# Down stage of a fused layer: third tile's product kept in its bank, first pair split over two engines, last pair's sums on VectorE

**Profile.** How to read it: one execution, slowest core, us unless ns; L and a number is a source line. 1 busy time by engine, 2 the same in 40 slices (tenths; PEclk the granted TensorE clock), 3 DMA queues, 4 the chain that set the end, 5 groups by cost and what they waited for, 6 DMA issues and landing times.

```text
span 946.4 us, 15338 instructions
## 1 busy us (share of the span) xinstructions
PE 870.6 (92%) x5195; PEld 619.2 (65%) x5195; DVE 653.4 (69%) x1669; ACT 470.9 (50%) x880; POOL 253.2 (27%) x223
## 2 busy tenths in 40 slices
PE   5899999999999999999999999999989997767886
PEld 4667777777777777777767676767666664333453
DVE  3565767676767576767676757676667866888697
ACT  2445353535454545444444454544435337777782
POOL 2222221212121222122221212122131013665054
PEclk9989999999999999999999999999987999999999
DMA  8200110101000001010100010000110000000033
GB/s 218 59 1 1 27 27 2 26 2 26 0 25 0 25 0 25 0 25 0 25 0 25 1 25 7 19 3 0 48 53 1 1 1 1 1 0 1 1 115 116
DMA packets 18852, 22.05 MB, mean 23 GB/s; under 512 B 3733, under 2 KB 15238, under 8 KB 18822
## 3 DMA queue, kind: packets, MB, share of 16 engines
q1 hardware_dynamic: 18822, 21.66, 8.2%
HBM read 16.20 MB, written 5.46 MB: 23 GB/s over the span
## 4 chain that ended last, share of the span: by engine, by line
PE 78%; POOL 6%; DVE 5%; issue 4%; ACT 4%; SPq 1%; DMA 1%; DVEq 0%; ACTq 0%; POOLq 0%
PE bank L802 13%; PE bank L791 12%; PE bank L683 10%; PE bank L710 9%; PE bank L638 6%; POOL wts L1536 4%; PE bank L624 3%; PE bank L662 3%; PE bank L778 3%; PE bank L749 3%; PE bank L763 3%; PE bank L829 2%; PE bank L632 2%; PE bank L669 1%; PE bank L699 1%
## 5 line engine op out<-in xcount | busy, mean ns | idle before, releaser
L1498 POOL TENSOR_TENSOR arena<-arena,poolc 128x3 f32<-128x3 f32 (+1 forms) x48 | 49.5, 1032 | 439.4 <-DVE arena L1202 439.4
L802 PE MATMUL bank<-wts,arena 128*128 128x256 f32 (+1 forms) x576 | 127.7, 379 | 0.0
L683 PE MATMUL bank<-arena,wts 128*128 128x333 f32 x384 | 120.0, 445 | 0.0
L802 PEld LDWEIGHTS bank<-wts,arena 128*128 128x128 f32 (+1 forms) x576 | 101.0, 176 | 24.0
L791 PE MATMUL bank<-arena,wts 128*128 128x333 f32 x384 | 112.6, 447 | 1.1 <-ACT arena L1031 0.2
L791 PEld LDWEIGHTS bank<-arena,wts 128*128 128x128 f32 x384 | 71.4, 189 | 39.6 <-ACT arena L1031 7.7
L710 PE MATMUL bank<-wts,arena 128*128 128x256 f32 x384 | 91.3, 387 | 0.0
L683 PEld LDWEIGHTS bank<-arena,wts 128*128 128x128 f32 x384 | 70.7, 190 | 26.2 <-DVE arena L1275 0.2
L710 PEld LDWEIGHTS bank<-wts,arena 128*128 128x128 f32 x384 | 72.6, 193 | 17.9 <-issue 7.9
L1351 DVE TENSOR_TENSOR h<-bank,arena 128x256 f32 (+3 forms) x48 | 17.3, 416 | 78.9 <-PE bank L802 78.9
L1038 ACT ACTIVATE arena<-bank,b1c 128x333 f32<-128x333 f32 x96 | 49.6, 534 | 35.4 <-PE bank L791 35.3
(11 more groups left out here) (187 smaller groups left out, 1704.0 us busy)
## 6 DMA issues: line engine op xcount, KB each, us to landing
arena<-in_x SPq DMA_DIRECT2D x32, 256.0 KB, 3.5
out<-wts SPq DMA_DIRECT2D x16, 256.0 KB
wts<-in_W SPq DMA_DIRECT2D x2, 768.0 KB, 5.6
arena<-in_txt SPq DMA_DIRECT2D x16, 77.0 KB
out<-wts SPq DMA_DIRECT2D x16, 77.0 KB
arena<-in_w_down SPq DMA_DIRECT2D x1, 704.0 KB, 5.3
arena<-in_w_gate SPq DMA_DIRECT2D x1, 640.0 KB, 4.1
arena<-in_w_up SPq DMA_DIRECT2D x1, 640.0 KB, 6.3
```

Source lines behind the costliest of these rows:

```text
L683: last = mm(bk[b][:, 0:T], W[:, k, m * P:(m + 1) * P], w.xn[:, k, 0:T], start=(k == 0), stop=(k == KC - 1))
L802: last = mm(bk[2 - t][0:n, 0:D], w.hid[:, k, t0:t0 + n], W2[:, k, :], start=(k == 0), stop=(k == MC - 1), skip_group_check=True)
L1498: g.tensor_tensor(w.rs[:, 0, 0:n], w.pw[:, 0, 0:n], poolc[:, 0:n], ALU.pow).then_inc(sem_r, 1)
```

**Timings so far.**

| | us |
|---|---|
| median of 3 runs | 952.38 (949.47 to 952.59) |
| the profiled execution's own time | 948.16 |
| its span in the profile | 946.4 |
| PE / DVE / ACT / POOL busy in the span | 870.6 / 653.4 / 470.9 / 253.2 |
| window of one pair, 923.6 to 930.0: PE / DVE / ACT / POOL busy | 5.43 / 6.29 / 3.89 / 3.37 |
| granted TensorE clock in that window; in 937.0 to 946.4 | 1.00; 0.80 |
| mean of one in the down stage: text product L1454, image product L1455, text sum L1459 (VectorE) | 0.406, 0.674, 0.616 |
| mean of one: take off L1442, clip L1446 (VectorE); image sum L1544 (GpSimd) | 1.194, 1.860, 1.566 |
| text sum L1459, clip L1446 and image sum L1544 at their shortest | 0.41, 1.20, 1.26 |
| first clip L1446, start and length; the pair's first product on TensorE, start | 889.16, 1.20; 892.24 |
| end of the clip of pair 2 (L1446, from 900.32) | 902.40 |

**Task.**

```python
def _act_fake_quant(x, clip_factor):
    scale = jax.nn.sigmoid(clip_factor) * jnp.max(jnp.abs(x)) / QMAX
    return jnp.clip(_ste_round(x / scale), -QMAX - 1.0, QMAX) * scale

def _weight_fake_quant(w):
    scale = jnp.max(jnp.abs(w), axis=1, keepdims=True) / QMAX
    return jnp.clip(_ste_round(w / scale), -QMAX - 1.0, QMAX) * scale
...
    xq = _act_fake_quant(x, clip_x[0])
    gate = jnp.einsum('bsh,ih->bsi', xq, _weight_fake_quant(w_gate))
    up = jnp.einsum('bsh,ih->bsi', xq, _weight_fake_quant(w_up))
    h = _act_fake_quant(jax.nn.silu(gate) * up, clip_down[0])
    return jnp.einsum('bsi,hi->bsh', h, _weight_fake_quant(w_down))
h = _L0_tok_ref(x, ...)
h = jnp.concatenate([h, txt], axis=1)
h = h + _L0_attn_ref(_layernorm(h, axis=-1), ...)
h = h + _L0_ffn_ref(_layernorm(h, axis=-1), ...)
```

**Change tried.** The product of the text tile is written back to its own bank, and the sum reads it there. The first pair's units 5 to 10 are scaled, rounded and clipped on VectorE while ScalarE does units 0 to 4. TensorE's filler has 26 multiplications instead of 44. For the last pair all products stay in their banks, VectorE does all sums, into the buffers that the products of the other pairs use, and the stores take them from there, so that these sums wait for no store. TensorE's use of a bank waits for the text sum instead of the image product; GpSimd's sum waits for the image product and the text sum.

```diff
--- before.py
+++ after.py
@@ -394,6 +394,8 @@
         of_ready = sem("of_ready")
         oe_ready = sem("oe_ready")
         oh_ready = sem("oh_ready")
+        hv_ready = sem("hv_ready")
+        last_ready = sem("last_ready")
         amax_ready = sem("amax_ready")
         across_ready = sem("across_ready")
         x_ready = [sem(f"x_ready{s}") for s in SLOTS]
@@ -541,14 +543,19 @@
             ffn(raw_u[:, 0:FC, :], A["w_up"][0:FC * P, :].rearrange("(a p) b -> p a b", p=P))
             ffn(raw_u[0:FH, FC, :], A["w_up"][FC * P:FF, :])
             ffn(raw_u[FH:P, FC, :], A["w_up"][FC * P:FF, :])
-            with sp.Fori(0, PAIRS) as i:
+            def store(j, b, ob):
+                sp.dma_start(out[bass.ds(j * T, L), :].rearrange("(t p) f -> p t f", p=P),
+                             ob[:, 0:2, :]).then_inc(out_done[b], 16)
+                sp.dma_start(out[bass.ds(j * T + L, TXT), :], ob[0:TXT, 2, :]).then_inc(out_done[b], 16)
+
+            with sp.Fori(0, PAIRS - 1) as i:
                 for b in SLOTS:
-                    j = i * 2 + b
-                    sp.wait_ge(of_ready, j + 3)
-                    ob = outbuf[b]
-                    sp.dma_start(out[bass.ds(j * T, L), :].rearrange("(t p) f -> p t f", p=P),
-                                 ob[:, 0:2, :]).then_inc(out_done[b], 16)
-                    sp.dma_start(out[bass.ds(j * T + L, TXT), :], ob[0:TXT, 2, :]).then_inc(out_done[b], 16)
+                    sp.wait_ge(of_ready, i * 2 + b + 3)
+                    store(i * 2 + b, b, outbuf[b])
+            for b in SLOTS:
+                sp.wait_ge(last_ready, b + 1)
+                sp.wait_ge(oh_ready, B + 3 + b)
+                store(B - 2 + b, b, otmp[b])
             for b in SLOTS:
                 sp.wait_ge(out_done[b], 32 * PAIRS + 32)
 
@@ -884,7 +891,7 @@
             def down(i, par, more):
                 pe.wait_ge(hq_ready, i + 1)
                 for b in SLOTS:
-                    pe.wait_ge(ot_ready, i * 2 + b + 1)
+                    pe.wait_ge(oh_ready, i * 2 + b + 1)
                     for t, (t0, n) in enumerate(TILE):
                         o = PS[4 * par + 2 * b + t // 2][0:n, (t % 2) * D:(t % 2 + 1) * D]
                         for a in range(FC):
@@ -893,7 +900,7 @@
                         last = mm(o, hq[par][rows, NU - 1, t0:t0 + n], wdT[rows, FC, :], start=False, stop=True)
                     last.then_inc(dn_done, 1)
 
-            busy(44)()
+            busy(26)()
             pair_loop(pe, down)
 
 
@@ -1091,7 +1098,6 @@
 
 
             def round_hidden(i, par, more):
-                act.wait_ge(sh_ready, 1)
                 a_(hidden[:, i, 0:NS, :], hidden[:, i, 0:NS, :], ACT.Copy, scale=sc[:, 5:6], bias=MAGIC).then_inc(ha_ready, 1)
                 a_(hidden[:, i, NS:NU, :], hidden[:, i, NS:NU, :], ACT.Copy, scale=sc[:, 5:6], bias=MAGIC).then_inc(hy_ready, 1)
                 act.wait_ge(ha_ready, i + 1)
@@ -1099,7 +1105,15 @@
                 nc.scalar.copy(carry[:], sc[:, 1:2])
                 a_(hq[par][:, 0:NS, :], hidden[:, i, 0:NS, :], ACT.Copy, bias=-MAGIC).then_inc(hb_ready, 1)
 
-            pair_loop(act, round_hidden)
+            act.wait_ge(sh_ready, 1)
+            a_(hidden[:, 0, 0:NS, :], hidden[:, 0, 0:NS, :], ACT.Copy, scale=sc[:, 5:6], bias=MAGIC).then_inc(ha_ready, 1)
+            act.wait_ge(ha_ready, 1)
+            nc.scalar.copy(carry[:], sc[:, 1:2]).then_inc(hy_ready, 1)
+            a_(hq[0][:, 0:NS, :], hidden[:, 0, 0:NS, :], ACT.Copy, bias=-MAGIC).then_inc(hb_ready, 1)
+            with act.Fori(0, PAIRS // 2 - 1) as i:
+                round_hidden(i * 2 + 1, 1, True)
+                round_hidden(i * 2 + 2, 0, True)
+            round_hidden(PAIRS - 1, 1, False)
 
 
         @block.vector
@@ -1445,26 +1459,43 @@
                 dve.wait_ge(hi_ready, i + 1)
                 ts_(hq[par], hq[par], QMAX, -QMAX - 1.0, ALU.min, ALU.max).then_inc(hq_ready, 1)
 
-            def rescale(i, par, b):
+            def first_hidden():
+                part, q = hidden[:, 0, NS:NU, :], hq[0][:, NS:NU, :]
+                dve.wait_ge(sh_ready, 1)
+                ts_(part, part, sc[:, 5:6], MAGIC, ALU.mult, ALU.add).then_inc(hv_ready, 1)
+                dve.wait_ge(hv_ready, 1)
+                ts_(q, part, MAGIC, QMAX, ALU.subtract, ALU.min).then_inc(hi_ready, 1)
+                dve.wait_ge(hi_ready, 1)
+                ts_(q, q, QMAX, -QMAX - 1.0, ALU.min, ALU.max)
+                dve.wait_ge(hb_ready, 1)
+                ts_(hq[0][:, 0:NS, :], hq[0][:, 0:NS, :], QMAX, -QMAX - 1.0, ALU.min, ALU.max).then_inc(hq_ready, 1)
+
+            def rescale(i, par, b, more):
                 j = i * 2 + b
                 dve.wait_ge(dn_done, j + 5)
                 dve.wait_ge(of_ready, j + 1)
-                dve.wait_ge(sh_ready, 1)
                 bank = PS[4 * par + 2 * b:4 * par + 2 * b + 2]
-                tt(otmp[b][0:TXT, 2, :], bank[1][0:TXT, 0:D], sdrow[0:TXT, :], ALU.mult).then_inc(oe_ready, 1)
-                tt(otmp[b][:, 0:2, :], bank[0][:].rearrange("p (a b) -> p a b", a=2),
-                   sdrow[:].unsqueeze(1).to_broadcast([P, 2, D]), ALU.mult).then_inc(ot_ready, 1)
+                two = bank[0][:].rearrange("p (a b) -> p a b", a=2)
+                sd2 = sdrow[:].unsqueeze(1).to_broadcast([P, 2, D])
+                text = bank[1][0:TXT, 0:D]
+                ob = outbuf[b] if more else otmp[b]
+                tt(text, text, sdrow[0:TXT, :], ALU.mult).then_inc(oe_ready, 1)
+                tt(otmp[b][:, 0:2, :] if more else two, two, sd2, ALU.mult).then_inc(ot_ready, 1)
                 dve.wait_ge(oe_ready, j + 1)
-                dve.wait_ge(out_done[b], i * 32 + 32)
-                tt(outbuf[b][0:TXT, 2, :], otmp[b][0:TXT, 2, :], h2[0:TXT, j, 2, :], ALU.add).then_inc(oh_ready, 1)
-
-            clip_hidden(0, 0)
+                if more:
+                    dve.wait_ge(out_done[b], i * 32 + 32)
+                tt(ob[0:TXT, 2, :], text, h2[0:TXT, j, 2, :], ALU.add).then_inc(oh_ready, 1)
+                if not more:
+                    dve.wait_ge(ot_ready, j + 1)
+                    tt(ob[:, 0:2, :], two, h2[:, j, 0:2, :], ALU.add).then_inc(last_ready, 1)
+
+            first_hidden()
 
             def down(i, par, more):
                 if more:
                     clip_hidden(i + 1, 1 - par)
                 for b in SLOTS:
-                    rescale(i, par, b)
+                    rescale(i, par, b, more)
 
             pair_loop(dve, down)
 
@@ -1477,7 +1508,7 @@
 
             for n, start in enumerate((zr_ready, zt_done, xq_ready, of_ready)):
                 g.memset(poolz[:, n:n + 1], 0.0).then_inc(start, 2)
-            for n, start in enumerate((ot_ready, dn_done)):
+            for n, start in enumerate((oh_ready, dn_done)):
                 g.memset(poolz[:, 4 + n:5 + n], 0.0).then_inc(start, 4)
             for b, start in enumerate(out_done):
                 g.memset(poolz[:, 6 + b:7 + b], 0.0).then_inc(start, 32)
@@ -1536,10 +1567,11 @@
                 g.tensor_scalar(zi[b], zy[b], MAGIC, MAGIC, ALU.add, ALU.subtract).then_inc(zr_ready, 1)
                 pool.wait_ge(zr_ready, j + 3)
                 g.tensor_scalar(zi[b], zi[b], QMAX, -QMAX - 1.0, ALU.min, ALU.max).then_inc(zi_ready, 1)
-            with pool.Fori(0, PAIRS) as i:
+            with pool.Fori(0, PAIRS - 1) as i:
                 for b in SLOTS:
                     j = i * 2 + b
-                    pool.wait_ge(oh_ready, j + 1)
+                    pool.wait_ge(ot_ready, j + 1)
+                    pool.wait_ge(oh_ready, j + 5)
                     pool.wait_ge(out_done[b], i * 32 + 32)
                     g.tensor_tensor(outbuf[b][:, 0:2, :], otmp[b][:, 0:2, :], h2[:, j, 0:2, :],
                                     ALU.add).then_inc(of_ready, 1)
```

**After the run.** The kernel now needs 0.85% less time.

The changed kernel took 943.22 us (median of 4 runs, 941.41 to 943.72), the kernel before 950.92 (4 runs, 949.37 to 952.59): a ratio of 0.9915, 95% interval 0.9889 to 0.9941, faster by 7.7 us. The forecast was 946.7, in 944.2 to 949.2.

The account below looks back on a forecast made before the run. The prediction took VectorE to set the down stage's pace, busy 6.29 of 6.40 us in a pair's window. Savings of 2.5 + 1.4 + 1.75 = 5.65 us gave 946.7 us, range 944.2 to 949.2.

Parts of the forecast that it names:

- The start: First pairs of the down stage: split and shorter filler end the clip of pair 2 near 899.9, not 902.4, saving 2.5 us.
- The steady pairs: Down stage after the first pairs: text sum no longer waits for GpSimd, about 0.28 us per pair, 1.4 us over five.
- The end: After the last product: VectorE sums without waiting for a store; final store starts near 942.3 instead of 944.07, saving 1.75 us.
- The way to a slower kernel: Down stage's first pairs: TensorE waits after fewer filler matmuls, clock halves, two pairs take 10.5 us, 955.0 total; slower: chance 0.02.
- the three terms: Down stage savings: 2.5 us to pair 2's clip, 1.4 over five more pairs, 1.75 before the final store; sum 5.65.

**Why the prediction was right in kind and too small.**

The forecast was 946.7 us, 5.65 less than 952.38; measured were 943.22. The main cause of the measured gain is a shorter down stage, taken from TensorE's transpose that opens it (at 882.59 us in the profile before) to the end. With TensorE's filler, the `busy` multiplications, at full clock it fell from 63.81 us to 57.46; with 3.4 us of half clock in the filler from 65.47 to 57.96. That is 6.3 to 7.5 us like for like, and 5.9 to 8.0 if the two kernels meet the clock differently; the time fell by 7.7 us (950.92 to 943.22), in later comparisons by 8.4 and 6.4. Each part was also run by itself: the first pair's split with the shorter filler took 2.50 us off the stage, the text product in its bank 2.10, the last pair's sums on VectorE 1.97.

- **The start was mis-sized; this is the step that failed.** The prediction read from one profile that the 44 filler matmuls took 9.66 us and that the split and a shorter filler would bring the end of the clip of pair 2 forward by 2.5 us. That held where the filler ran at full clock: from the transpose to the end of that clip the change saved 2.78 us (19.81 to 17.03). With half clock in both kernels it saved 3.95 (21.51 to 17.56). In two further profiles of the unchanged kernel the filler took 11.35 and 11.34 us, since the granted clock fell to its lower level, 1.2 GHz, as it began. The first product waits for the filler's last matmul, so the whole stage was 1.7 us longer (65.47 and 65.50 us). With 26 matmuls the same stretch of half clock stretches the filler from 5.78 to 7.46 us, but the stage only by 0.5: when the first sequence's products are done (894.08 in the profile after), VectorE is still at the clip of the second pair (to 894.91). The prediction had asked of the clock only whether a short filler lets it fall, not what its fall does to the long one.
- **The base and the profile did not belong together.** The 5.65 us were subtracted from 952.38, the median of three runs between 949.47 and 952.59, while the profile that they were read from took 948.16. From the 950.92 of the comparison the same saving gives 945.3, inside the range but still above the 943.22 measured; from the profile's own time it gives 942.5.
- **The steady pairs were right.** VectorE sets the pace, and the text sum no longer waits for GpSimd: 0.96 to 0.41 us. The prediction said that the operation behind it would then meet the same add and that about 0.28 of the 0.55 us would be left as a saving per pair. It now takes 1.41 instead of 1.19, and the period fell by 0.33, from 6.37 to 6.04; over five pairs 1.65 us (31.84 to 30.19) against a forecast of 1.4. TensorE's 5.3 us, which the prediction set beside VectorE's 6.29 of 6.40, stand as 5.43 in the table; nothing hangs on it. The Trainium skill, "SBUF — State Buffer", section "Who interferes with whom", says that VectorE and GpSimd share a pair of ports that one instruction holds to its end, and that VectorE needs it with two inputs from SBUF or in its modes that use two ports, but not with at most one input from SBUF outside those. The trace agrees for the sum: with one input from a bank it is free of the wait. The clip has one input, in SBUF, and still takes 2.09 us instead of 1.20; that would fit a mode of two ports, but no run here shows its mode.
- **The end was right.** The prediction let VectorE do the last sums with no store to wait for. The part behind the last clip fell by 1.93 us, from 12.16 to 10.23, against 1.75. No sum waits for a landing store, and four VectorE operations (0.43, 0.69, 0.41, 0.68 us) lie between the last product and the last store.
- **The way to a slower kernel did not come about.** The prediction feared that TensorE, out of filler, would wait and run two pairs at half clock, for 955.0 us. The split pair is ready 5.44 us behind the transpose, before the shorter filler ends (5.78), so TensorE does not wait. The short filler and the split pay together: cut to 26 matmuls without the split the kernel showed no gain (ratio 0.9999, 0.9989 to 1.0010), and with the split but 44 matmuls kept it gained only 0.37% (0.9963).

At full clock the three terms thus measured 2.78 + 1.65 + 1.93 = 6.36 us for 5.65. What the time fell beyond that fits slower executions of the kernel before, by the mean granted clock that is on record for each later one. 36 of its 53 executions had 0.984, as its profile with full clock in the filler, and took 949.2 us in the mean; 15 had 0.982, as both profiles with half clock there, and took 950.8; the one at 0.980 took 952.4, the one at 0.989 took 946.1. In a comparison where all had 0.984 the time fell by 6.4 us. Of the four runs behind the 950.92 two took 949.4 and two 952.5, with no clock on record; 949.4 less 6.36 is 943.0, and 943.22 was measured.

Open is the rest. A mean clock does not say where the half clock lay, so that it lay in the filler of the slower runs is not shown run by run; of the eleven profiles of all kernels five had it there. The part ahead of the stage varied too, from 879.2 to 884.7 us in the profiles; its code was not changed, and no profile shows it shorter because of the change. The fall of 8.4 us in one later comparison (949.93 to 941.51) is over a microsecond more than these stretches give, and its rest has no cause on record.

**What to carry to other kernels.**

A filler that is to keep TensorE's clock up is on the path as soon as it ends after the work that it bridges is ready: measure when that is, end the filler there, and when the preparation gets shorter, shorten both together. Before a saving of a few us is subtracted, see whether the profile read is a median one: its own time stood 2.8 us under the median of the runs here, and in other profiles of the same kernel a stretch of half clock alone made 1.7 us. A wait for another engine inside an instruction can move on to the next one, as here from the text sum (0.55 us less) to the operation behind it (0.22 us more), so count the gain up to that one.

**What the runs showed of the hardware.**

- With the same 2.8 us of idle TensorE ahead of the transpose, the granted clock fell to its lower level within 0.3 us of the transpose in four profiles, 1.4 us ahead of it in one, and not at all there in six: 44 matmuls took 9.66, 11.35 and 12.24 us, 26 took 5.78, 7.28 and 7.46. Per matmul that is 0.216 us at full clock, from (9.66 - 5.78) / 18. The Trainium skill, "TensorE: Matmul & The Clock Gate", section "Wait — 56ns, not 53.3ns?", gives 215.7 ns from start to start for this width when warm and 426.7 cold; the first agrees, and the weight loads of the slow stretch start 0.43 us apart.
- The part ahead of the down stage, the same operations in all kernels, held about 27 us of half clock in nine of the eleven profiles and took 882.6 to 884.2 us there; with about 14 us it took 879.2, with about 31 us 884.7.
- A product written back to the bank it came from costs VectorE what it costs into SBUF (text tile 0.41 to 0.43 us against 0.40 to 0.42, two image tiles 0.69 against 0.67).
